# Ten row tiles of an expert, cut 4, 4, 2 instead of 4, 3, 3

## The edit

The list of blocks is changed. All loops take their bounds from it: the second block has four tiles, the third has two, and the gathers, the row splits, the result additions and the widths of layer 1 follow. The chunks at which rows and weights are handled (`TURN`, `SPLIT_NEXT`) and the buffers stay.

```diff
 def experts(nc, k, a):
 
-    BLOCKS = [(0, 4), (4, 3), (7, 3)]
+    BLOCKS = [(0, 4), (4, 4), (8, 2)]
     assert sum(n for _, n in BLOCKS) == SLOT_TILES
     LAST = len(BLOCKS) - 1
     STEPS = len(BLOCKS) * HC
```

## The program it belongs to

```python
C = k * int(CAP_FACTOR * ((N + E - 1) // E))      # 2 * int(1.25 * 512) = 1280
buf = jnp.zeros((E * C + 1, D), x.dtype).at[pos.reshape(-1)].set(xk)
disp = buf[:E * C].reshape(E, C, D)
h = jax.nn.silu(jnp.einsum('ecd,ehd->ech', disp, fc1_w) + fc1_b[:, None, :])
y = jnp.einsum('ech,ehd->ecd', h, fc2_w) + fc2_b[:, None, :]
ybuf = jnp.concatenate([y.reshape(E * C, D), jnp.zeros((1, D), y.dtype)], 0)
combined = jnp.sum(gates[..., None] * ybuf[pos], axis=1)
```

## Baseline

| | before |
|---|---|
| profiled execution | 3145.22 us |
| span of its records | 3143.4 us |
| TensorE (PE) busy | 2801.5 us, 89% |
| VectorE (DVE) busy | 1721.5 us, 55% |
| ScalarE (ACT) busy | 741.0 us, 24% |
| GpSimd (POOL) busy | 668.7 us, 21% |
| gathers (L1591) | 304, 1024 ns each |
| additions to memory (L1599) | 80, 1646 ns each to issue |

### One profiled run, no edit

How to read it: one execution, slowest core, us unless ns; L and a number is a source line. 1 busy time by engine, 2 the same in 40 slices (tenths; PEclk the granted TensorE clock), 3 DMA queues, 4 the chain that set the end, 5 groups by cost and what they waited for, 6 DMA issues and landing times.

```text
span 3143.4 us, 44229 instructions
## 1 busy us (share of the span) xinstructions
PE 2801.5 (89%) x16984; PEld 2299.6 (73%) x16984; DVE 1721.5 (55%) x3224; ACT 741.0 (24%) x1316; POOL 668.7 (21%) x809
## 2 busy tenths in 40 slices
PE   6999967678889974999999999999999999999970
PEld 4777745556646643888898898898898898888960
DVE  4555468666737556635635535545445446346348
ACT  2333323321122220312312212212222122123110
POOL 1110010000023213123223233233242222222111
PEclk9999988899988977999999999999999999999995
DMA  4000002521011161312413323323223213123145
GB/s 164 4 3 3 1 4 42 96 43 29 13 51 46 57 234 41 101 38 49 106 25 68 87 37 74 77 43 79 64 45 88 53 44 98 37 44 98 34 118 214
DMA packets 288334, 200.32 MB, mean 64 GB/s; under 512 B 154816, under 2 KB 222256, under 8 KB 288176
## 3 DMA queue, kind: packets, MB, share of 16 engines
q1 hardware_dynamic: 260848, 145.92, 16.6%
q0 software_dynamic: 21568, 41.97, 7.6%
q10 hardware_dynamic: 5760, 10.28, 0.9%
HBM read 143.04 MB, written 55.05 MB: 63 GB/s over the span
## 4 chain that ended last, share of the span: by engine, by line
PE 47%; DVE 7%; issue 2%; ACT 2%; DMA 1%; SPq 0%; POOL 0%; DVEq 0%; POOLq 0%
PE e_p_h L1852 8%; PE e_p_y L1869 8%; PE e_p_h L1854 8%; PE e_p_y L1871 8%; PE e_p_y L1870 8%; PE e_p_h L1853 8%; DVE e_w_tr L1693 1%; DVE e_w_l L1700 1%; DVE e_w_l L1699 1%; DMA e_w_raw<-in_L_ffn_fc_w 1%; ACT e_hid L1664 1%; ACT e_w_h L1642 1%; DVE e_hid_h L1722 1%; DVE e_stats L54 1%; DVE e_rows_tr L1706 0%
## 5 line engine op out<-in xcount | busy, mean ns | idle before, releaser
L1722 DVE CAST e_hid_h<-e_hid 128x384 fp32r<-128x384 f32 (+1 forms) x384 | 148.7, 387 | 748.3 <-PE e_p_y L1871 539.3
L1852 PE MATMUL e_p_h<-e_rows_h,e_w_h 128*128 128x384 f32 (+1 forms) x1536 | 545.6, 355 | 6.4 <-DVE e_rows_l L1820 4.0
L1854 PE MATMUL e_p_h<-e_rows_h,e_w_l 128*128 128x384 f32 (+1 forms) x1536 | 546.5, 356 | 0.0
L1853 PE MATMUL e_p_h<-e_rows_l,e_w_h 128*128 128x384 f32 (+1 forms) x1536 | 543.6, 354 | 0.0
L1869 PE MATMUL e_p_y<-e_w_h,e_hid_h 128*128 128x512 f32 x1280 | 506.6, 396 | 0.0
L1870 PE MATMUL e_p_y<-e_w_l,e_hid_h 128*128 128x512 f32 x1280 | 505.1, 395 | 0.0
L1871 PE MATMUL e_p_y<-e_w_h,e_hid_l 128*128 128x512 f32 x1280 | 505.1, 395 | 0.0
L1591 POOL DMA_INDIRECT e_got<-normed_rows,e_index x304 | 311.3, 1024 | 82.0 <-issue 76.9
L1852 PEld LDWEIGHTS e_p_h<-e_rows_h,e_w_h 128*128 128x128 f32 x1536 | 288.9, 188 | 42.8 <-DVE e_w_l L1700 5.8
L1853 PEld LDWEIGHTS e_p_h<-e_rows_l,e_w_h 128*128 128x128 f32 x1536 | 288.7, 188 | 31.1
L1586 POOL TENSOR_TENSOR e_pool_gap<-ones 128x1 f32<-128x1 f32 x184 | 49.8, 273 | 1210.0 <-DVE e_y L1740 811.4
(11 more groups left out here) (303 smaller groups left out, 3759.6 us busy)
## 6 DMA issues: line engine op xcount, KB each, us to landing
e_w_raw<-in_L_ffn_fc_w SPq DMA_DIRECT2D x512, 64.0 KB, 2.1
e_w_raw<-in_L_ffn_fc_w SPq DMA_DIRECT2D x128, 256.0 KB
x_resident<-in_x SPq DMA_DIRECT2D x8, 1024.0 KB, 5.1
f_w<-in_L_ffn_W SPq DMA_DIRECT2D x32, 256.0 KB, 4.4
s_w<-in_L_ffn_W SPq DMA_DIRECT2D x32, 256.0 KB, 3.7
x_rows<-x_resident SPq DMA_DIRECT2D x8, 1024.0 KB, 4.3
normed_rows<-r_xn SPq DMA_DIRECT2D x8, 1024.0 KB, 4.5
sum_rows<-r_xn SPq DMA_DIRECT2D x8, 1024.0 KB, 6.6
```

What stands on the lines that cost most here:

```text
L1722: nc.vector.tensor_copy(hid_h[:, bank, 0:w], hid[:, 0:w]).then_inc(s_hh, 1)
L1852: mm(o, hi, rows_h[:, b, cols], start=b == 0, stop=False)
L1853: mm(o, hi, rows_l[:, b, cols], start=False, stop=False)
L1854: last = mm(o, lo, rows_h[:, b, cols], start=False, stop=b == DC - 1)
```

## On the chip

Slower: a run takes 2.4% more time than it did.

The changed kernel takes 3231.42 us, the median of six runs (3214.43 to 3236.24); the kernel before, timed beside it, 3148.57 us. The ratio of the runs is 1.024, with a 95% interval of 1.0217 to 1.0262 (the two medians alone divide to 1.026): slower. The prediction was 3224 us, with a range of 3180 to 3275. The profiled execution took 3221.36 us, 10 us under the median; it is compared with that of the kernel before, 3145.22 us.

The account below looks back on a forecast made before the run. TensorE was taken to bound the experts' stage. 3146 us, plus 77 (11 us for each of seven experts), minus 5 at the end gave 3218, up to some 20 more for the clock; predicted 3224 us, range 3180 to 3275.

Parts of the forecast that it names:

- Columns stay columns: Experts' stage on TensorE: ten tiles stay ten, 22 us each; narrow matmuls lose at worst 5 us per expert.
- GpSimd as the late one: Last block: four additions hold GpSimd 20.0 us, third row tile lands at 26.7; VectorE, asking at about 17, waits about 10.
- Little lead: Last block: TensorE's lead of a step or so hides little of VectorE's wait of about 10 us.
- The second gather: Last block: the gather about 5 us behind the first takes 2.5 us more per expert.
- The clock: After each TensorE wait: a lower granted clock could add up to some 20 us to the sum of 3218.
- central sum: Whole kernel: 3146 + 77 - 5 = 3218 us, before any loss by a lower granted clock.
- The end: After the last matmul: two additions follow instead of three, about -5.5 us.

## Looking back

### Why the prediction was right

The main cause is shown: the row tiles of the next expert reach VectorE too late in the two-tile block, TensorE waits for the hidden values behind them, and comes back at the lower clock. Four additions of results held GpSimd for 21.0 us ahead of the gathers. In each of the seven experts that have a successor VectorE then waited 8.30 to 9.13 us for the third tile, and TensorE behind it 8.73 to 9.58 us, which is 63.6 of the 70.7 us that it waited for hidden values in all; before the change it did not wait for them. The change took the kernel from 3148.57 to 3231.42 us; with two additions moved behind the gathers and the row transposes spread over every second step, the same blocks took 3149.0 us against 3151.28 for the kernel before, and with the old blocks a delay of the gathers by 16.8 us alone took the kernel from 3156.12 to 3241.98 us.

- **Columns stay columns: right.** The forecast was that ten tiles cost the same however they are cut, and that narrow matmuls lose at worst 5 us per expert. In the changed kernel matmuls of 256 columns start 0.12 us apart, and once no gather was late (two additions moved, transposes spread) an expert took 223.7 us, against 223.6 before. The Trainium skill, page "TensorE: Matmul & The Clock Gate", section "Back-to-back issue gap", gives N / 2.4 GHz + 2.5 ns for isolated matmuls, by which an estimate for 256 columns is 0.109 us; the matmuls of this trace, which follow each other in a stream, start 0.01 us further apart.
- **GpSimd as the late one: right.** Four additions were to hold it 20.0 us and the third row tile to land 26.7 us after the first of them; in one expert read from the trace it was held 21.0 us, and VectorE started on the tile at 27.5. VectorE was to ask for it at about 17 us, and asked at 18.8: steps of 2.8 us, as forecast, but row transposes that hold the chain of VectorE and ScalarE 3.55 us each. Its wait, about 10 us by the forecast, was 8.70.
- **Little lead: right, and for a reason that was not seen.** TensorE's lead was to hide a little and hid nothing (8.70 us of VectorE's wait became 9.12 of TensorE). With the old blocks and delayed gathers 17.29 us became 11.96, so in three-tile steps the lead took 5.3 us. In two-tile steps the row transposes ahead, 3.55 us each against steps of 2.8 us, had eaten it: TensorE had waited 0.47 us in each of the seven experts before any tile was late.
- **The second gather: mis-sized.** It was to cost 2.5 us more for an expert. VectorE waited 1.43 to 2.58 us for it, but TensorE's waits behind the long one were 0.66 us at most and 3.8 us in all seven experts: it was still at the lower clock when that tile came (0.60 from 2650 to 2655 us), in a step of 5.1 us.
- **The clock: left out of the central sum, and larger than the forecast made it.** The sum of 3218 us had 11 us for each of seven experts, with up to 20 us more for the clock, of which 6 went into the 3224. Measured were 10.1 us of waits and about 2.3 us of the lower clock, 12.7 us in all for an expert and 88.7 for seven. What comes beside the waits is 18 us in all, against the 6 of the forecast. The second gather had been put about 14 us too dear over seven experts (17.5 against 3.8), so the two errors nearly cancel: that 3224 us came within 7 us of the median and 3 us of the profiled execution is in part luck.
- **The end: right in sign and size.** About 5.5 us were to be saved by one addition less after the last matmul; the trace has 6.8.

What stays open is how the 70.7 us of waits split between the fourth addition, the pace of the gathers and the steps with a row transpose. Holding two additions back left 32.9 us, spreading the transposes left 24.7, and only both left 4.7. The gains overlap, so no single share belongs to one of them. With two additions held back GpSimd stood idle 4.00 to 5.05 us ahead of the first gather until one of the two buffers was free, so there the buffers and no longer the additions set its time. A third buffer was not tried, and neither was a row transpose in every step with all tiles on time.

### What to carry to other kernels

When a block gets smaller, ask of every queue beside it whether its work shrinks with the block: here the backlog of additions did not, as it belongs to the block before: the additions ahead of the last block grew from three to four and met steps a third shorter. Compare the moment at which a side queue can deliver with the moment at which the fastest consumer asks, and compare its pace (5.2 us for a gathered tile) with the step (2.8 us). Count also that a wait of TensorE can cost more than its length: after 9.12 us of waiting, the next step ran at the lower clock and lost another 2.3 us.

### What was not expected of the hardware

- An addition of one row tile to memory took GpSimd about 1.6 us to issue, but it landed, and so let the next one start, only 4.8 to 7.1 us after that issue began (63 additions of the changed kernel, in which each waits for the one before); 11.7 of the 21.0 us of four additions are waiting for the transfers (4.42 us ahead of the fourth).
- The granted clock fell after shorter waits than 9 us too: with two additions held back TensorE waited 1.43 and then 2.31 us within two steps, and the window behind them had 0.67. The clock fell so in six of the seven experts; in the seventh, after waits of 1.43 and 2.32 us, it stayed at 1.00. In that run an expert lost 6.3 us, of which 4.7 were waits.

```profile
2614.49 0.50 PE L1874 MATMUL e_p_y<-e_w_h,e_hid_h 128*128 128x512 f32 x1 [1.43 <-DVE e_hid_l L1729]
...
2619.89 0.78 PE L1874 MATMUL e_p_y<-e_w_h,e_hid_h 128*128 128x512 f32 x1 [2.31 <-DVE e_hid_l L1729]
```

```profile
2620.00:2625.00 5.00, 5.00 (x21) 4.33 (x22) 3.83 (x8) 1.99 (x4) 3.52 (x4) 0.67 0.34 37
```
